# Weighted distances kept in the four adjacency buffers, and the output rows moved between conv2's outer points

**Profiler page.** The page is one execution under the profiler, slowest core; times in us unless marked ns, Lnnn a source line. Parts: engine busy times, 40 slices in busy tenths (PEclk is TensorE's granted clock), DMA queues, the critical chain, the costliest instruction groups (busy, mean ns, idle before and its releaser), DMA issues.

```text
span 2396.5 us, 34573 instructions
## 1 busy us (share of the span) xinstructions
PE 2189.6 (91%) x13268; PEld 1322.7 (55%) x13268; DVE 1573.5 (66%) x3277; ACT 909.4 (38%) x1598; POOL 559.8 (23%) x481
## 2 busy tenths in 40 slices
PE   6498989899898999989899998989989898998988
PEld 5464654647465464745547464554746455474644
DVE  6866665767766576675657667565866756586673
ACT  3242443424344342434425243342524334242432
POOL 1022231312223131232303213230321323031230
PEclk9789999999999999999999999999999999999999
DMA  5211030202103020110302112030211203021011
GB/s 194 78 45 53 19 97 18 89 27 67 58 18 97 18 89 27 62 62 18 97 18 77 39 54 71 12 103 19 76 40 54 70 10 104 20 72 44 27 53 36
DMA packets 68762, 133.79 MB, mean 56 GB/s; under 512 B 8437, under 2 KB 12149, under 8 KB 68597
## 3 DMA queue, kind: packets, MB, share of 16 engines
q1 hardware_dynamic: 65958, 128.96, 17.3%
q10 hardware_dynamic: 2640, 2.62, 0.3%
HBM read 114.32 MB, written 17.24 MB: 55 GB/s over the span
## 4 chain that ended last, share of the span: by engine, by line
PE 67%; DVE 10%; ACT 9%; POOL 7%; issue 6%; DMA 1%; SPq 0%; ACTq 0%; DVEq 0%; POOLq 0%
PE ps L1359 33%; PE ps L1515 16%; PE ps L1452 9%; POOL a_lo L834 6%; PE ps L1467 4%; ACT a_hi L912 3%; ACT evac L870 2%; DVE E L1129 2%; PE ps L1371 1%; ACT E L905 1%; POOL m_lo L830 1%; DVE mix L1197 1%; DVE mix L1180 1%; DVE mix L1187 1%; PE ps L1436 1%
## 5 line engine op out<-in xcount | busy, mean ns | idle before, releaser
L1515 PE MATMUL ps<-seq_hi,w_hi 128*128 128x257 f16 x1792 | 493.3, 275 | 0.0
L834 POOL TENSOR_TENSOR a_lo<-E,a_hi 128x512 f16<-128x512 f32 x256 | 328.1, 1284 | 704.8 <-ACT a_hi L912 704.8
L1515 PE MATMUL ps<-seq_lo,w_hi 128*128 128x257 f16 x1792 | 492.8, 275 | 0.0
L1515 PE MATMUL ps<-seq_hi,w_lo 128*128 128x257 f16 x1792 | 492.6, 275 | 0.0
L905 ACT ACTIVATE E<-ps,nsq 128x512 f32<-128x512 f32 x256 | 175.9, 687 | 354.0 <-POOL a_lo L834 282.7
L1129 DVE SCALAR_TENSOR_TENSOR E<-E,adj 128x512 f32<-128x512 f32 x256 | 176.3, 689 | 130.4 <-ACT E L905 130.4
L1452 PE MATMUL ps<-a_hi,m_hi 128*128 128x512 f16 x512 | 202.0, 394 | 46.0 <-ACT evac L925 46.0
L841 POOL TENSOR_TENSOR a_hi<-hf,a_lo 128x512 f32<-128x512 f32 x64 | 80.8, 1285 | 593.3 <-ACT a_lo L979 593.3
L1515 PEld LDWEIGHTS ps<-seq_lo,w_hi 128*128 128x128 f16 x1792 | 176.4, 98 | 64.5 <-issue 5.0
L1452 PE MATMUL ps<-a_lo,m_hi 128*128 128x512 f16 x512 | 201.1, 393 | 0.0
L1452 PE MATMUL ps<-a_hi,m_lo 128*128 128x512 f16 x512 | 200.7, 392 | 0.0
(11 more groups left out here) (218 smaller groups left out, 4164.1 us busy)
## 6 DMA issues: line engine op xcount, KB each, us to landing
adj<-in_adj_t SPq DMA_DIRECT2D x256, 256.0 KB, 2.7
xrow<-in_x SPq DMA_DIRECT2D x16, 512.0 KB
tr<-in_x SPq DMA_DIRECT2D x32, 256.0 KB, 2.8
out<-c2f SPq DMA_DIRECT2D x32, 256.0 KB, 2.3
out<-tr SPq DMA_DIRECT2D x32, 256.0 KB, 2.2
xrow<-in_x SPq DMA_DIRECT2D x16, 484.0 KB
c2f<-in_x SPq DMA_DIRECT2D x32, 242.0 KB
w_raw<-in_weights SPq DMA_DIRECT2D x8, 512.0 KB, 4.5
```

The lines of the kernel that those rows point to most:

```text
L834: nc.gpsimd.tensor_tensor(a_lo[:, j % T], E[:, j % 2], a_hi[:, j % T], ALU.subtract).then_inc(pool_alo, 1)
L1515: ins = nc.tensor.matmul(ps[:, bank, 0:V + 1], w[:, col:col + P], v[:, k, s, a:a + V + 1], start=(k == 0 and a == 0 and i == 0), stop=(k = ...
```

**Starting point.**

| what | value |
|---|---|
| time, median of 3 runs | 2390.36 us (2389.94 to 2395.66) |
| the profiled execution's own time | 2398.26 us |
| its span in the trace | 2396.5 us |
| its mean granted TensorE clock | 0.968 of full speed |
| busy: TensorE / VectorE / ScalarE / GpSimd | 2189.6 (91%) / 1573.5 (66%) / 909.4 (38%) / 559.8 us (23%) |
| chain that ended last, by engine | TensorE 67%, VectorE 10%, ScalarE 9%, GpSimd 7% |
| weighing a piece, L1129, VectorE | 689 ns mean, x256 |
| casting a piece, L912, ScalarE | 621 ns mean, x256 |
| `adj` load, 256 KB, x256 | 2.7 us median from issue to landing |

**Task.**

```python
h = relu(layernorm(x))
c = bn1(conv1d(h.T, conv1_w)); c = relu(c)          # kernel size 1
c = bn2(conv1d(c, conv2_w, pad=8))                  # kernel size 17
x_conv = relu(c + h.T).T
s = h @ w_se.T + b_se                               # 3 numbers per node
dist = sq[:, :, None] + sq[:, None, :] - 2 * s @ s.T
A = exp(-dist) * adj                                # 1024 x 1024
x_nmp = A @ relu(h @ w_msg.T + b_msg)
x_in = concat([x_conv, x_nmp])
# GRU gates r, z, n from x_in and h
out = x + (1 - z) * n + z * h
```

**Change tried.** The weighing writes its product into the `adj` buffer instead of back into `E`. The cast and the subtraction read it from there. A buffer `E` may therefore be overwritten once its piece is weighed (`a_done`), where it had to wait for the subtraction (`pool_alo`); an `adj` buffer may be loaded again only after the subtraction, where it was free after the weighing. VectorE gets one more wait ahead of a tile that shares `E`'s memory. `to_rows` of the previous sample is called after conv2's outer points of the first input half, where it was called before conv2.

```diff
             def load_adj(b, j):
-                wait(sp, a_done, PIECES * b + j + 1 - ADJ_RING)
+                wait(sp, pool_alo, PIECES * b + j + 1 - ADJ_RING)
...
                     pool.wait_ge(act_ahi, PIECES * b + j + 1)
-                    nc.gpsimd.tensor_tensor(a_lo[:, j % T], E[:, j % 2], a_hi[:, j % T], ALU.subtract).then_inc(pool_alo, 1)
+                    nc.gpsimd.tensor_tensor(a_lo[:, j % T], adj[:, j % ADJ_RING], a_hi[:, j % T], ALU.subtract).then_inc(pool_alo, 1)
...
                 def exponential(j):
                     act.wait_ge(pe_dist, PIECES * b + j + 1)
-                    wait(act, pool_alo, PIECES * b + j - 1)
+                    wait(act, a_done, PIECES * b + j - 1)
...
                     wait(act, pe_piece, PIECES * b + j - T + 1)
-                    nc.scalar.activation(a_hi[:, j % T], E[:, j % 2], ACT.Copy).then_inc(act_ahi, 1)
+                    nc.scalar.activation(a_hi[:, j % T], adj[:, j % ADJ_RING], ACT.Copy).then_inc(act_ahi, 1)
...
                     dve.wait_ge(act_exp, PIECES * b + j + 1)
-                    nc.vector.scalar_tensor_tensor(E[:, j % 2], E[:, j % 2], ASCALE, adj[:, j % ADJ_RING],
+                    nc.vector.scalar_tensor_tensor(adj[:, j % ADJ_RING], E[:, j % 2], ASCALE, adj[:, j % ADJ_RING],
                                                    ALU.mult, ALU.mult).then_inc(a_done, 1)
...
                     if i == 0:
                         dve.wait_ge(pe_dist, PIECES * (b + 1))
+                        dve.wait_ge(a_done, PIECES * (b + 1))
...
-                if not first(b):
-                    to_rows(b - 1)
-
                 def stacks():
...
                     for m in range(C):
                         for point in (Z0, INF):
                             product(m, point, (k,))
+                    if k == 0 and not first(b):
+                        to_rows(b - 1)
```

**After the run.** Change in run time: -4.1%.

| | before | after |
|---|---|---|
| time, median (lowest to highest) | 2390.15 us (2388.38 to 2395.66), 4 runs | 2295.84 us (2288.77 to 2298.65), 4 runs |
| the profiled execution's own time | 2398.26 us | 2288.77 us |
| its span | 2396.5 us | 2287.0 us |
| its mean granted TensorE clock | 0.968 | 0.981 |
| TensorE busy | 2189.6 us | 2141.7 us |

The ratio is 0.959, 95% interval 0.9569 to 0.9610: 94 us less. The two profiled executions lie 109.5 us apart, because the one of before took longer than each of the four runs in the table and the one of after is the shortest of its four. Differences read from the two traces are therefore some 15 us larger than that of the medians.

A forecast was written before the change was run, and what follows sets the result against it. TensorE was taken to bound the kernel, held up by the pieces where the change acts. Savings of 75 (waits) + 35 (clock) + 7 (rows), about 117 us, gave 2275 us, range 2250 to 2325.

The forecast's parts named there:

- A chain of 2.59 us a piece: On ScalarE and GpSimd: exponential, cast and subtraction run serially, 0.69 + 0.62 + 1.28 us; TensorE wants pieces faster.
- The first tap's wait down to 10 us in all: TensorE ahead of conv2's first tap: of 42.5 us waiting, up to 1 us a sample stays, say 10 us.
- VectorE's pace: VectorE, weighings with conv2's sums between: about 2.1 us a piece, roughly matching the places of the pieces on TensorE.
- The 46.0 us ahead of the second half's passing: TensorE's wait there stays, hanging on the tap, its addition, the weighing behind it, the cast and two evictions.
- The moved rows: TensorE's 7.1 us of waiting for messages go; VectorE's additions come late enough to lose nothing.
- The clock gives back 35 us: TensorE's granted clock falls behind the waits, about 3.4 us lost per sample, 54 us in all; 35 counted as gained.
- Slower, by loads that land too late: Loads held until the subtraction land over 8 us late instead of 2.7, starving the ring: about 2420 us; slower 0.03.

**Why the prediction was right, and what it mis-sized.**

The forecast was 2275 us within 2250 to 2325; 2295.84 us were measured, 94 us less than before where 117 were forecast. The main cause is the wait that the change takes off the exponential: the exponential no longer stands behind GpSimd's subtraction of two pieces back, and TensorE's waits ahead of the distances (43.0 us before) are gone. With only that wait put back, and everything else of the change kept, the kernel took 2403.65 us; with the buffers alone and the rows at their old place it took 2292.52 us.

- **A chain of 2.59 us a piece, exponential, cast and subtraction one after the other, holds TensorE up: right.** Before, ScalarE waited 282.7 us for GpSimd's subtractions ahead of exponentials; after, it waits there for TensorE only. TensorE's 43.0 us ahead of distances went to nothing.
- **The first tap's wait down to 10 us in all: mis-sized.** The first tap is a group of conv2 matmuls whose PSUM bank ScalarE copies out behind a cast. Its wait fell from 42.5 to 18.8 us, 1.2 us a sample. The step that failed is VectorE's pace, put at about 2.1 us a piece, with a weighing at the 0.69 us of before. Once subtractions run freely they run beside weighings, and VectorE is held while GpSimd runs: the mean rose to 1.01 us, 1.65 at the most. With GpSimd's subtractions left out, the mean was 0.69 again, the tap's wait was gone and the time 2278.05 us. The Trainium skill, SBUF — State Buffer, section "SBUF: two separate sides", says that VectorE instructions with two SBUF inputs and a GpSimd instruction that reads SBUF lock one port pair for a whole instruction. The traces agree: sums with two SBUF inputs went from 0.41 to 1.38 us beside a subtraction, and one with an operand in PSUM stayed at 0.42.
- **The 46.0 us ahead of the second half's passing (messages times the later eight pieces) stay: right,** to the tenth. The trace shows them ended by the eviction (L925) as before, in all 16 samples. That they hang on the tap, its addition, the weighing behind it, the cast and two evictions is read from the lists; no run took one of these away.
- **The moved rows (the transposes of the previous sample's output, now between conv2's outer points) give 7.1 us: wrong.** I said that VectorE's additions to them come late enough to lose nothing. They come late, and that is the loss: TensorE reaches an inner point earlier and finds its bank still holding rows, for 13.1 us in all. The work in front of those additions on VectorE had not moved. This is the end of one such wait, on TensorE and on VectorE after:

```profile
1096.67 0.28 PE L1513 MATMUL ps<-seq_hi,w_hi 128*128 128x257 f16 x1 [0.86 <-DVE tr L1027]
```

```profile
1094.53 1.48 DVE L1062 TENSOR_TENSOR seq_lo<-mix,seq_hi 128x1280 f16<-128x1280 f32 x1
1095.93 1.28 DVE L1027 TENSOR_TENSOR tr<-ps,tr 128x512 f32<-128x512 f32 x2
```

  The old place cost more than its 7.1 us of idle time. TensorE's time in the transposes fell too, by 8.0 us, with the waits between them gone (before, then after):

```profile
L1385 PE MATMUL ps<-eye,a_hi 128*128 128x128 f32 x256 | 40.3, 293 | 13.6 <-DVE acts L1072 7.1 <-DVE a_hi L1325 6.6
```

```profile
L1386 PE MATMUL ps<-eye,a_hi 128*128 128x128 f32 x256 | 32.3, 282 | 6.6 <-DVE a_hi L1326 6.6
```

  So the move took some 15 us away, and the 13.1 us with the breaks that go with them (priced below) bring about as much. Within the whole change it makes no difference that can be told: 2295.84 us with it, 2292.52 without. With the rows alone moved the kernel took 2403.98 us, 0.5% more than before (interval 0.3 to 0.6%).
- **The clock gives back 35 us: right in kind, too much for the medians.** The forecast took 3.4 us lost in one sample times 16, 54 us, and counted 35 of them. That sample was among the worst. Read in steps of 2 us, the trace of before has a drop of the clock at the tap in all 16 samples; 13 of these cost 1.7 us and three 3.4 us. After the change none comes at the tap. At the passing, seven of the 16 samples have one in either trace. By (1 - clock) x span, an estimate, the two profiled executions lost 76.7 and 43.5 us, 33 us apart. But the profiled execution of before took longer than any run in its table. Thirteen other runs of before had a median clock of 0.969, those of them between 2388 and 2392 us, as in the table, 0.970 to 0.972; the four of after had 0.976 to 0.981. That makes 69 to 74 us against about 50, so some 19 to 24 us.
- **Slower, by loads that land too late: did not come.** A load took 2.7 us to landing, as before, and the weighing waited for exponentials in 15.9 of its 17.1 us.

One sample shows how it adds up. From one first tap to the next, the trace of before takes 139.8 us in a sample with one drop of the clock (615.03 to 754.83 us), the trace of after 133.4 us in one with none (726.42 to 859.85): 6.4 us. The waits ahead of distances make 2.7 of them, the tap's shorter wait 1.5, the clock 1.7, the rows next to nothing. The last 0.5 us are, by an estimate, what a wait costs beside its idle time: conv2's matmuls start 0.11 us apart in the trace and last 0.27, so each break in their row costs 0.16 us more than the idle time shown, and three breaks a sample are gone.

Over the whole execution, 43.0 + 42.5 - 18.8 = 66.7 us come from the pieces' waits and, as estimates, about 8 from the breaks, none from the rows and 19 to 24 from the clock: 93 to 98 us, for 94 measured. Against the forecast of 117 us, 9 are missing at the tap, 7 at the rows and 11 to 16 at the clock; the breaks, which it did not count, gave some 8 back. So some of what the forecast missed was made up by luck.

**What to carry to other kernels.**

When a buffer is freed by the last of several readers, look for the reader that is both slow and not needed by the next writer; moving the shared value into a buffer with a longer ring takes that reader off the path. Before adding up an engine's pace from mean durations, ask which other engine will now run beside it: a group's mean holds only for the overlap it was measured under. Work moved ahead on TensorE gains nothing when a bank further on is freed by an engine whose list did not move.

**What the runs showed of the hardware.**

VectorE's hold-up by GpSimd shows as a longer instruction, not as idle time or a wait: a 128x512 float32 weighing took from 0.68 to 1.65 us, and no view names GpSimd. Only the two timelines laid together, or the run without GpSimd's work, show it.

The clock did not follow the length of one wait alone. A tap's wait of 2.65 us was followed by a drop in all 16 samples of before, the longer one of 2.87 us ahead of the passing in seven of 16. Before, a tap's wait of 2.65 us, with waits of 0.36 and 1.20 us in the 6 us ahead of it, was followed by half speed (1.2 of 2.4 GHz), here costing 1.7 us (window and length, then busy us and count by engine, granted clock, DMA):

```profile
1320.00:1322.00 2.00, 0.21 (x1) 0.13 (x2) 0.69 (x1) 1.48 (x3) 0.62 (x2) 0.84 0.43 131
1322.00:1324.00 2.00, 2.00 (x6) 0.70 (x5) 0.00 (x0) 1.16 (x2) 0.75 (x1) 0.50 0.44 128
1324.00:1326.00 2.00, 2.00 (x11) 0.98 (x10) 1.39 (x3) 0.04 (x1) 1.15 (x1) 0.81 0.01 3
```

After, the tap's wait of 1.17 us in one sample was followed by full speed, and the 2.87 us ahead of that sample's passing by a drop, as the last three of these lines show:

```profile
1260.00:1262.00 2.00, 1.85 (x10) 0.99 (x11) 1.06 (x2) 1.30 (x3) 2.00 (x3) 1.00 0.49 153
1262.00:1264.00 2.00, 2.00 (x14) 1.21 (x13) 1.96 (x3) 0.17 (x1) 0.85 (x1) 1.00 0.73 207
...
1272.00:1274.00 2.00, 1.00 (x5) 0.51 (x6) 2.00 (x4) 2.00 (x4) 1.95 (x2) 1.00 0.00 0
1274.00:1276.00 2.00, 2.00 (x7) 0.71 (x5) 1.97 (x3) 0.07 (x1) 0.89 (x1) 0.56 0.45 133
1276.00:1278.00 2.00, 2.00 (x7) 0.77 (x6) 1.97 (x6) 0.00 (x0) 0.00 (x0) 0.59 0.40 129
```

In the sample whose tap came at 1126.72 us, the clock stayed at 1.00 behind the same 2.88 us wait. The clock's spread goes with that of the time: the four runs of after had 0.976 to 0.981 and took 2298.65 to 2288.77 us, 0.4% apart, and 0.005 of the span is 11 us.
